# Graph network on 50,000 nodes: longer lags between TensorE's products and their readers in the three passes that spread node features, with more PSUM places and node slots

## What was changed

All of it is inside `spread`. The product of a group gets four places instead of two (two banks, each split into partitions 0 to 63 and 64 to 127), the destination rows get three banks instead of two, and nodes have nine slots instead of six. VectorE's `end` and `back` stand two turns behind instead of one, `combine` five instead of three, `n_finish` eight instead of five; TensorE's `dst_side` three instead of two, `n_transposes` four instead of three, `n_outs` six instead of four; ScalarE's `finish` two instead of one and `n_take` five instead of three. TensorE's list begins with `weights`. GpSimd's loop and every operation's shape are the same, except that two fills at the start cover nine slots.

```diff
-                SLOTS, NODE_SLOTS = 4, 6
+                SLOTS, NODE_SLOTS, BANKS = 4, 9, 3
+                product = lambda k: bank[k % 4 // 2][k % 2 * D:(k % 2 + 1) * D]
...
-                                     x1_out[0:used, s % 2, :, 0:D]).then_inc(x1_saved[s % 2], 16)
+                                     x1_out[0:used, k % 2, :, 0:D]).then_inc(x1_saved[k % 2], 16)
...
-                    pipelined(sp, ((0, load), (5, some(save_nodes)), (0, some(load_nodes))), down=True, lead=5, slots=SLOTS)
+                    pipelined(sp, ((0, load), (8, some(save_nodes)), (0, some(load_nodes))), down=True, lead=8, slots=SLOTS)
...
-                        t_.wait_ge(spread_out, at(k, back=2))
-                        t_.matmul(bank[s % 2][0:D], w_row[:, l, 0:D], wide[:, bass.ds(g * GE + 1, GE)], start=True, stop=True).then_inc(through, 1)
+                        t_.wait_ge(spread_out, at(k, back=4))
+                        t_.matmul(product(k), w_row[:, l, 0:D], wide[:, bass.ds(g * GE + 1, GE)], start=True, stop=True).then_inc(through, 1)
...
-                        t_.wait_ge(self_ready, at(k, back=2))
+                        t_.wait_ge(self_ready, at(k, back=BANKS))
...
-                            last = t_.matmul(bank[2 + s % 2][:, t * EDGE_W:(t + 1) * EDGE_W], here, w_edge_full[:, l + 1],
+                            last = t_.matmul(bank[2 + k % BANKS][:, t * EDGE_W:(t + 1) * EDGE_W], here, w_edge_full[:, l + 1],
...
-                    pipelined(t_, ((4, some(n_outs)), (0, weights), (3, some(n_transposes)), (2, dst_side)), down=True, slots=SLOTS)
+                    pipelined(t_, ((0, weights), (6, some(n_outs)), (4, some(n_transposes)), (3, dst_side)), down=True, lead=6, slots=SLOTS)
...
-                    pipelined(v, ((3, some(n_normalize)), (1, end), (5, some(n_finish)), (1, back), (3, combine), (2, some(n_variance)),
-                                  (1, some(n_sum)), (1, some(n_center))), down=True, lead=5, slots=SLOTS)
+                    pipelined(v, ((3, some(n_normalize)), (2, end), (8, some(n_finish)), (2, back), (5, combine), (2, some(n_variance)),
+                                  (1, some(n_sum)), (1, some(n_center))), down=True, lead=8, slots=SLOTS)
...
-                    pipelined(s_, ((1, finish), (3, some(n_take)), (2, some(n_scales)), (1, some(n_squares))), down=True, slots=SLOTS)
+                    pipelined(s_, ((2, finish), (5, some(n_take)), (2, some(n_scales)), (1, some(n_squares))), down=True, lead=5, slots=SLOTS)
```

More of the change, by code:

```diff
@@ L1097, in save_nodes @@
                         sp.dma_start(tables[L - 1][bass.ds((k + first_group) * GN2, used * NODE_T2)].rearrange("(p j) f -> p j f", j=NODE_T2),
-                                     x1_out[0:used, s % 2, :, 0:D]).then_inc(x1_saved[s % 2], 16)
+                                     x1_out[0:used, k % 2, :, 0:D]).then_inc(x1_saved[k % 2], 16)
                         sp.dma_start(node_rows[bass.ds((k + first_group) * GN2, used * NODE_T2)].rearrange("(p j) f -> p j f", j=NODE_T2),
-                                     x1_out[0:used, s % 2]).then_inc(x1_saved[s % 2], 16)
+                                     x1_out[0:used, k % 2]).then_inc(x1_saved[k % 2], 16)
                     sp.wait_ge(ones_set, 3)
@@ L1130, in n_transposes @@
                         for j in range(NODE_T2):
-                            last = t_.transpose(bank[4][0:D + 1, j * P:(j + 1) * P], n_norm[:, s, j], ident[:])
+                            last = t_.transpose(bank[5][0:D + 1, j * P:(j + 1) * P], n_norm[:, s, j], ident[:])
                         last.then_inc(n_in_psum, 1)
@@ L1137, in n_outs @@
                         for j in range(NODE_T2):
-                            last = t_.matmul(bank[5 + k % 2][:, j * D:(j + 1) * D], n_norm_t[:, j * P:(j + 1) * P], w_node[:], start=True, stop=True)
+                            last = t_.matmul(bank[6 + k % 2][:, j * D:(j + 1) * D], n_norm_t[:, j * P:(j + 1) * P], w_node[:], start=True, stop=True)
                         last.then_inc(n_out, 1)
@@ L1153, in end @@
                         v.wait_ge(through, at(k))
-                        v.scalar_tensor_tensor(out=bank[s % 2][0:D], in0=keep[:, s % 2], scalar=0.0, in1=bank[s % 2][0:D],
+                        v.scalar_tensor_tensor(out=product(k), in0=keep[:, s % 2], scalar=0.0, in1=product(k),
                                                op0=ALU.is_equal, op1=ALU.mult).then_inc(ended_ready, 1)
@@ L1160, in back @@
                         v.wait_ge(wide_ready, at(k, back=2))
-                        v.tensor_tensor_scan(out=h_new[:, s % 2, ::-1], data0=keep[:, s % 2, ::-1], data1=bank[s % 2][0:D, ::-1],
+                        v.tensor_tensor_scan(out=h_new[:, s % 2, ::-1], data0=keep[:, s % 2, ::-1], data1=product(k)[:, ::-1],
                                              initial=h_new[:, 1 - s % 2, 0:1], op0=ALU.mult, op1=ALU.add).then_inc(spread_out, 1)
@@ L1165, in combine @@
                         tiles = bass.ds(g * TPG, TPG)
-                        here = bank[2 + s % 2][:, 0:TPG * EDGE_W].rearrange("p (t w) -> p t w", w=EDGE_W)
+                        here = bank[2 + k % BANKS][:, 0:TPG * EDGE_W].rearrange("p (t w) -> p t w", w=EDGE_W)
                         v.wait_ge(gathered[s], turn * (16 * TPG) + 16 * TPG)
@@ L1195, in n_finish @@
                         v.wait_ge(x1_saved[k % 2], 32 * (k // 2) + 16)
-                        v.tensor_tensor(x1_out[:, k % 2, :, 0:D], bank[5 + k % 2][:, 0:NODE_T2 * D].rearrange("p (j f) -> p j f", f=D), nodes[:, s], ALU.add).then_inc(x1_ready, 1)
+                        v.tensor_tensor(x1_out[:, k % 2, :, 0:D], bank[6 + k % 2][:, 0:NODE_T2 * D].rearrange("p (j f) -> p j f", f=D), nodes[:, s], ALU.add).then_inc(x1_ready, 1)
                     for signal in (n_summed, n_centered, n_summed2, n_normed, x1_ready):
@@ L1229, in n_take @@
                         s_.wait_ge(n_out, at(k, back=1))
-                        s_.activation(n_norm_t[:], bank[4][0:D + 1, :], ACT.Copy).then_inc(n_t_ready, 1)
+                        s_.activation(n_norm_t[:], bank[5][0:D + 1, :], ACT.Copy).then_inc(n_t_ready, 1)
                     for signal in (n_squared, n_logged, n_rstd, n_t_ready):
                         s_.sem_inc(signal, AHEAD)
-                    pipelined(s_, ((1, finish), (3, some(n_take)), (2, some(n_scales)), (1, some(n_squares))), down=True, slots=SLOTS)
+                    pipelined(s_, ((2, finish), (5, some(n_take)), (2, some(n_scales)), (1, some(n_squares))), down=True, lead=5, slots=SLOTS)
         def attention_step(l):
```

## What the kernel has to compute

```python
h = relu(layernorm(x))
for i in range(4):                              # attention layers, H = 4 heads, self loops added
    fs = (h @ Ws[i]).reshape(N, H, D)
    e  = leaky_relu(el[src_e] + er[dst_e], 0.2) # el, er: fs against attn_l, attn_r
    alpha = softmax of e over the edges of each destination
    h = segment_sum(alpha * fs[src_e], dst_e).sum over heads, + bias
x = x + h + h_bias
h = relu(layernorm(x))
total = batch_norm(concat(h[src], h[dst], edge_attr) @ W_full + b_full)   # h[src]: the reference's atom_src
msg = sigmoid(filter half) * softplus(core half)
x = x + softplus(h + batch_norm(segment_sum(msg, dst)))
```

## Where the time went without the edit

| | |
|---|---|
| median of 3 runs | 2832.66 us |
| the profiled execution's own time | 2826.16 us |
| its span in the trace | 2824.4 us |
| mean granted TensorE clock, share of full | 0.765 |
| VectorE busy | 2135.0 us (76%) |
| TensorE busy | 1895.5 us (67%) |
| GpSimd busy | 1405.0 us (50%) |
| ScalarE busy | 1062.3 us (38%) |
| first `spread`: first gather issued to last `combine` done | 729.5 to 976.7 us |
| last `combine` of the second and of the third `spread` | 1421.0 and 1867.1 us |

### One profiled run, no edit

How to read it: one execution, slowest core, us unless ns; L and a number is a source line. 1 busy time by engine, 2 the same in 40 slices (tenths; PEclk the granted TensorE clock), 3 DMA queues, 4 the chain that set the end, 5 groups by cost and what they waited for, 6 DMA issues and landing times. The chain is left out here.

```text
span 2824.4 us, 38108 instructions
## 1 busy us (share of the span) xinstructions
PE 1895.5 (67%) x10670; PEld 1363.8 (48%) x10670; DVE 2135.0 (76%) x3725; ACT 1062.3 (38%) x2340; POOL 1405.0 (50%) x1455
## 2 busy tenths in 40 slices
PE   2665445378799758799838789737779993111586
PEld 2554444355566435466425556425546662000585
DVE  5776676678787578788568787659989986777597
ACT  0433333222233123243112243212126667665586
POOL 6777777210577600277700077730037774777333
PEclk9766666589775579877569986759979996555798
DMA  3444444288455158555238755318953331222474
GB/s 72 129 130 117 114 106 112 56 212 226 120 143 122 29 144 228 143 146 137 57 77 227 193 133 135 83 22 231 230 141 86 85 85 43 67 76 80 164 236 158
DMA packets 393480, 359.65 MB, mean 127 GB/s; under 512 B 182252, under 2 KB 291113, under 8 KB 393252
## 3 DMA queue, kind: packets, MB, share of 16 engines
q1 hardware_dynamic: 344660, 305.79, 38.9%
q0 software_dynamic: 43904, 48.80, 9.6%
q10 hardware_dynamic: 4708, 2.62, 0.4%
HBM read 234.97 MB, written 126.09 MB: 128 GB/s over the span
## 5 line engine op out<-in xcount | busy, mean ns | idle before, releaser
L1075 POOL DMA_INDIRECT edge<-table,row_of_source x588 | 557.1, 947 | 728.4 <-POOLq L851 550.1
L1307 POOL DMA_INDIRECT edge<-table,row_of_x x196 | 187.9, 959 | 284.2 <-POOLq L851 223.0
L961 DVE TENSOR_TENSOR_SCAN wide<-keep,wide,banks 64x256 f32<-64x256 uint8 x392 | 290.2, 740 | 8.5 <-DMA keep<-keep_row 0.7
L950 DVE TENSOR_TENSOR scaled_t<-banks,alpha_of 128x1024 f32<-128x1024 f32 x196 | 239.7, 1223 | 73.9 <-DMA alpha_of<-alpha_rows 69.5
L1021 PEld LDWEIGHTS banks<-w_row,wide 128*128 128x128 f32 x1568 | 191.9, 192 | 147.7 <-DVE wide L961 144.7
L1123 PEld LDWEIGHTS banks<-w_edge_full,wide 128*128 128x128 f32 x1176 | 212.6, 271 | 99.4 <-issue 66.5
L1116 PE MATMUL banks<-wide,w_row 128*64 128x512 f32 x294 | 238.1, 907 | 31.8 <-DVE h_new L1161 20.8
L1021 PE MATMUL banks<-w_row,wide 128*128 128x68 f32 (+1 forms) x1568 | 219.4, 283 | 59.1 <-DVE wide L961 56.2
L1013 PE MATMUL banks<-scaled_t,w_heads 128*64 128x256 f32 x1568 | 219.7, 402 | 54.8 <-DVE scaled_t L950 52.9
L1214 ACT ACTIVATE wide<-h_new 64x512 f32<-64x512 f32 x147 | 92.6, 630 | 433.7 <-DVE h_new L1161 429.0
L1559 POOL DMA_INDIRECT node_rows<-rows_conv,scatter_row x196 | 200.3, 1022 | 91.6 <-issue 57.0
(11 more groups left out here) (291 smaller groups left out, 4247.8 us busy)
## 6 DMA issues: line engine op xcount, KB each, us to landing
alpha_of<-alpha_rows SPq DMA_DIRECT2D x392, 256.0 KB, 4.2
node_rows<-x_out SPq DMA_DIRECT2D x97, 256.0 KB
wide<-node_rows SPq DMA_DIRECT2D x48, 512.0 KB, 4.3
table<-chain_rows SPq DMA_DIRECT2D x147, 136.0 KB
table<-rows SPq DMA_DIRECT2D x147, 136.0 KB, 3.2
nodes<-in_x_dram SPq DMA_DIRECT2D x97, 128.0 KB, 3.0
table<-x_out SPq DMA_DIRECT2D x97, 128.0 KB
out_dram<-n_soft SPq DMA_DIRECT2D x48, 256.0 KB, 2.4
```

The source lines that it names most:

```text
L950: v.tensor_tensor(scaled_t[:, s], bank[6 + s].unsqueeze(1).broadcast_to([P, 2, GE]), alpha_of[k % len(alpha_in)][:], ALU.mult).then_inc(sc ...
L961: v.tensor_tensor_scan(out=wide[0:D, bass.ds(first + 1, HALF_E)], data0=keep[:, s, half * HALF_E:(half + 1) * HALF_E], data1=bank[2 + s][h ...
L1075: pool.indirect_dma_start(out=edge[:, at_tile], out_offset=None, in_=tables[l], in_offset=bass.IndirectOffsetOnAxis(ap=row_of_source[:, at ...
L1307: pool.indirect_dma_start(out=edge[:, tile, 0:D], out_offset=None, in_=tables[l], in_offset=bass.IndirectOffsetOnAxis(ap=row_of_x1[:, tile ...
```

## Forecast, written ahead of the run

GpSimd's gathers were taken to bound the spreads; 2832.66 us less 0 to 3.6 us of its scan waits, likely nothing, gave a predicted 2832.2 us, between 2828.0 and 2837.0 us, with 0.83 for the same.

## On the chip

Run time went up by 4.3%.

The changed kernel takes 2952.99 us (median; 2938.46 to 2962.9), the kernel before 2829.55 us in the same comparison. The ratio is 1.0432, with a 95% interval of 1.041 to 1.0454.

A forecast was written before the change was run, and what follows sets the result against it.

The forecast's parts named there:

- The bound: In each spread GpSimd, untouched by the change, sets the length: 196 gathers make 245 of roughly 247 us.
- ahead: At the end of a spread VectorE idles 4.37 us for the last gathers; TensorE and ScalarE are likewise ahead by then.
- the sum: Whole kernel: 2832.66 us minus 0 to 3.6 us of GpSimd's scan waits, plus possibly a slightly longer fill at the start.
- VectorE's 30.4 us of waiting for statistics and 18.4 us for products: Off the path in one spread; if shortened, these waits come back as a longer wait for gathers at the end.
- The strongest way to slower: GpSimd's four-group scan rule bites where VectorE lags: 5 us in each of three spreads, 2847.7 us; chance of slower 0.09.

## Looking back

### Why the prediction of no change was wrong

**The bound was read rightly, its margin was not.** The prediction said that GpSimd's gathers set the length of a `spread`: 196 gathers at 1.25 us make 245 of 248 us. That holds for the kernel before, and for the changed one with the transposes a turn later (2833.49 us) or with the node product ahead of the weights (2831.43 us): neither differs measurably from before. But it called the other engines "ahead" without measuring by how much. In 27 turns of the first `spread` in which TensorE has all its node work, VectorE went from scan to scan in 5.01 us on average, and GpSimd takes 5.0 us for four gathers. There was no margin in a turn. The only slack was the lead of four groups, some 20 us in each `spread`.

**The step that failed: the change was taken as one that only removes waits, so the sum had no term for a longer turn.** VectorE's 30.4 us of waiting for statistics and 18.4 us for products were expected to shrink. The waits for products did, to 2.6 us; the waits for statistics more than doubled, to 68.3 us, and VectorE's turn grew from 5.01 to 6.86 us. The lags and the order of the lists put a new chain into each node turn, which could be read from the diff. The node product of group k-1, ScalarE's copy of group k and TensorE's transposes of group k+1 need each other in that order, through one buffer and one bank. With lags 6, 5 and 4 all three fall into the same turn. Before, the lags were 4, 3 and 3, so the copy ran beside other work of TensorE.

**The main cause of the slowdown, shown by edits:** those three lags, in a list of TensorE that has nothing to do between the node product and the transposes. With the transposes moved back by one turn, and nothing else, the kernel took 2833.49 us. With the order of the node product and the weights exchanged, it took 2831.43 us though the lags stayed. The node side of the change put alone into the kernel before took 2953.97 us, as much as the whole change (2952.99 us). What it did to a turn has two parts. At the half clock a turn of TensorE grew from 6.25 to 7.33 us, 0.83 us of it idle for the copy. And more of the time went by at the half clock: the mean granted clock over those 27 turns fell from 0.72 to 0.56.

**How one engine's gap became everybody's.** The engines run their lists in order. The statistics of a group stand behind the copy in ScalarE's list (the copy starts at 861.83 us, the logarithm right behind it at 862.32 us), VectorE's first operation of a turn is the normalization that needs them (862.87 us), and the scan comes after it. This agrees with the Trainium skill, page "PSUM — Partial Sum Buffer", section "Engine vs sequencer instructions", by which ScalarE's and VectorE's queues are strictly first in, first out, and matmuls start in program order. Over the three spreads GpSimd then waited 140.9 us for scans, where it was 4.3 us.

**The strongest way to slower named the right wait, with the wrong cause and size.** The prediction had GpSimd wait for the scan because the scan stands one turn further back, once in each `spread`, 5 us each, 2847.7 us. The scan's longer lag itself cost nothing that can be measured: it was kept in the kernel with the exchanged calls, at 2831.43 us. What costs is a longer turn, in every turn. The node side alone, with the scan's lag as before, still brought 126.6 us of such waits, and with the rule taken out of GpSimd's loop altogether the kernel still took 2946.11 us. From rows: 27 turns at 6.86 - 5.0 = 1.86 us are 50 us in a `spread`; 40 to 43 us were lost in each. The difference is taken to be lead that GpSimd still had at their start; no run measured it.

**The granted clock is a large part of the loss, and was not isolated.** At the full clock the chain costs hardly anything. Counted from node product to node product, with the node side alone three turns at a granted clock of 1.00 took 4.34 to 4.36 us with the gap before the transposes in them. In the kernel before, turns at 1.00 took 3.86 to 4.51 us, most of them 4.35 or 4.36 us, because TensorE waited for the same copy there, before its node product (8.4 us in 11 waits in the first `spread`). From the timelines of PE, first the kernel before, then the node side alone:

```profile
803.33 1.10 PE L1138 MATMUL banks<-w_node,n_norm_t 65*128 65x64 f32 x8 [0.38 <-ACT n_norm_t L1230]
...
807.68 1.10 PE L1138 MATMUL banks<-w_node,n_norm_t 65*128 65x64 f32 x8 [0.82 <-ACT n_norm_t L1230]
```

```profile
766.53 1.10 PE L1138 MATMUL banks<-w_node,n_norm_t 65*128 65x64 f32 x8
768.47 0.62 PE L1131 MATMUL banks<-ident,n_norm 128*65 128x128 f32 x4 [0.83 <-ACT n_norm_t L1230]
```

At 4.35 us a turn GpSimd with its 5.0 us would still set the pace, so the loss needs the half clock. The changed kernel had no turn wholly at full in this stretch; its shortest, 5.23 us, had 0.81 or 0.82. As an estimate from turns of 6.25 and about 4.3 us before, and of 7.33 us and the 4.35 us of the node side alone for after: with the mix of levels that gives 5.01 us before, the longer turn accounts for 0.4 of the 1.85 us, and with the mix that gives 6.86 us, for 0.9 us. The rest, 0.9 to 1.4 us, comes with more turns at the half clock. With the transposes moved back, a turn at the half clock was that of before again (6.26 us), and the pace was still 5.48 us at a mean clock of 0.63; GpSimd's lead hid that. Why the clock was low more often in one order of the calls than in another stays open.

### What to carry to other kernels

Where engines run fixed lists with lags, write down for each single-buffered hand-over which turn its writer and its reader fall into: a chain of reader and writer that used to span two turns can close up within one when lags are spread, and then its latency can be paid in every turn. What it costs has to be read at both levels of the clock: here 1.08 us in a turn at the half clock and next to nothing at the full one. A raised lag gives slack only where places grow with it; here the node product moved by two turns and the transposes by one, over one buffer and one bank. And for an engine that "is not the bottleneck", compare its pace per turn with that of the bound before calling it free: 5.01 against 5.0 us is no margin.

### What was not expected of the hardware

TensorE's mean granted clock in the same stretch (770 to 890 us) went by kernel: 0.71 before, 0.56 after, 0.58 with the node side alone, 0.61 with the transposes moved back, 0.82 with the node product ahead of the weights. Between the last two the order of two calls and one lag differ, and the number of TensorE's matmuls that they had in the stretch is 482 and 553. What brings the chip to one level or the other wasn't tested. In the first `spread` of the kernel with 0.82, VectorE's turns were the shortest (4.91 us), and it gained nothing in time, as GpSimd sets the length.

VectorE's masking of the product took 0.689 us (median) in the changed kernel against 0.680 us before, and its scan 1.273 against 1.262 us. The three other kernels with the four places (the transposes moved back, the calls exchanged, GpSimd without its rule) have the same 0.689 and 1.273 us; the node side alone, where the places are as before, has 0.680 and 1.262 us. Over 147 scans and maskings it is about 3 us of an engine with idle time. Whether the place or the company of TensorE in the bank makes it was left open.
